# Destination terms from the projection, turned in 32x32 blocks, in a three-layer graph network on one core

### Which function is being tuned?

```python
# heads: xp = x @ W_proj;  xh = xp split into 8 heads of 32
a_src = einsum('bhnk,hk->bhn', xh, W_att[:, :k]);  a_dst = einsum('bhnk,hk->bhn', xh, W_att[:, k:])
scores = leaky_relu(a_src[:, :, :, None] + a_dst[:, :, None, :] + b_att, 0.2)     # then masked by A, softmax
out = relu(einsum('bhij,bhjk->bhik', att, xh));  x = layernorm(x + out)
# three times (l = 0, 1, 2):
si = x @ attn_w[l, :d];  sj = x @ attn_w[l, d:]
scores = leaky_relu(si[:, :, None] + sj[:, None, :] + attn_b[l], 0.2)             # masked by A or the diagonal
agg = softmax(scores) @ x;  h = layernorm(x + agg) * g1 + beta1
x = layernorm(h + gelu(h @ W1[l] + b1[l]) @ W2[l] + b2[l]) * g2 + beta2
# at the end: layernorm(x_in + x)
```

### What was edited?

The projection now produces the destination terms too (272 columns for 264), and the product with 8 output rows is gone. The terms of a group, 4 graphs x 8 heads, stand as 32 columns; VectorE turns them in four 32x32 blocks (128 partitions), adds the bias, and four DMAs store runs of 32 elements. The units' terms are turned and stored in the same way. x's turning moves a half to one step forward in a slot, and a first slot ahead for the early groups; other PSUM banks take it. The constants are prepared in three pieces, in different slots.

```diff
             def head_terms_out(k):
-                sp.wait_ge(s_xb_free, 3 * k + 3)
-                sp.dma_start(head_terms[k], rows0[:, :]).then_inc(s_rows_out, 16)
+                sp.wait_ge(s_terms0, k + 1)
+                for b in range(P // BL):
+                    sp.dma_start(head_terms[k].rearrange("h (g b i) -> b (h g) i", g=G, i=BL)[b],
+                                 terms0[b * BL:(b + 1) * BL, :]).then_inc(s_rows_out, 16)
...
             def unit_terms_through(k, l):
                 r = rank[k, l]
-                sp.wait_ge(s_sd, (r + 1) * G)
-                sp.dma_start(unit_terms[r].rearrange("(g p) -> p g", g=G), sd[:, r % 2, G:2 * G],
-                             allow_slow_non_contiguous=True)\
-                  .then_inc(s_sd_out, 16)
-                sp.wait_ge(s_sd_out, 16 * (r + 1))
+                sp.wait_ge(s_sdT, r + 1)
+                for b in range(P // BL):
+                    sp.dma_start(unit_terms[r].rearrange("(g b i) -> b g i", g=G, i=BL)[b],
+                                 endsT[b * BL:b * BL + G, r % 2, :]).then_inc(s_sd_out, 16)
+                sp.wait_ge(s_sd_out, 16 * (P // BL) * (r + 1))
...
             def project(...):
-                    mm = pe.matmul(project_bank(k, g)[:, 0:D + H], xT[:, d, c], wp[:, d, 0:D + H],
+                    mm = pe.matmul(project_bank(k, g)[:, 0:PW], xT[:, d, c], wp[:, d, :],
...
-            def dst_rows(k):
-                pe.wait_ge(s_xb_free, 3 * k + 2)
-                for d in range(KD):
-                    mm = pe.matmul(x_bank(k)[0:H, :], wp[:, d, D + H:PW], xT[:, d, :], start=d == 0, stop=d == KD - 1)
-                mm.then_inc(s_xb, 1)
...
             def slot(j):        # TensorE
                     if f == 4 and after:
+                        if xk is not None:
+                            pe.wait_ge(s_xb_free, KD * (xk + 1))
                         turn_norm(*after)
-                    if xk is not None:
-                        if f in (3, 4):
-                            turn_x(xk, f - 3, done[0] * H + done[2][-1] + 1)
-                        if f >= 4:
-                            project(xk, f - 4, batches_until(done[0], done[1] + 1))
-                        if f == 5:
-                            dst_rows(xk)
...
                     if now:
                         down(*now, f)
+                    if xk is not None:
+                        if f == 2:
+                            if after:
+                                pe.wait_ge(s_sum["n1"], rank[after] * G + G)
+                            turn_x(xk, 0)
+                            turn_x(xk, 1)
+                        if 3 <= f < 7:
+                            project(xk, f - 3, done[0] * H + done[2][-1] + 1)
...
+            def head_terms_ready(k):        # VectorE
+                dve.wait_ge(s_src, (k + 1) * G)
+                wait(dve, s_rows_out, 16 * (P // BL) * k)
+                dve.transpose(ends0_T[:, :], ends0[:, k % 2, 1, :, :].rearrange("p h g -> p (h g)")).then_inc(s_ends0_T, 1)
+                dve.wait_ge(s_ends0_T, k + 1)
+                dve.tensor_scalar(terms0[:, :], ends0_T[:, :], batt[:, 0:1], None, ALU.add).then_inc(s_terms0, 1)
...
+            def turn_dst(k, l):
+                r = rank[k, l]
+                dve.wait_ge(s_sd, (r + 1) * G)
+                dve.transpose(endsT[:, r % 2, :], ends[:, r % 2, :]).then_inc(s_sdT, 1)
...
             def slot(j):        # VectorE
                     for g in range(2, G):
                         src_dst(*latest, g)
+                    turn_dst(*latest)
+                if xk is not None:
+                    head_terms_ready(xk)
```

More of the change, by code:

```diff
@@ L93, in graph_network @@
     RX, RS, RE0, RE1, RW, RG = 8, 4, 2, 6, 6, 4
+    BL = 32
     HC = KH + 2
@@ L116, in graph_network @@
         bias1_part = sb("bias1_part", [P, NB])
-        batt = sb("batt", [H, 1])
+        batt_in = sb("batt_in", [P, H])
+        batt = sb("batt", [P, BL])
         attb = sb("attb", [P, L])
@@ L135, in graph_network @@
         xh = sb("xh", [P, 2, G, H, HC])
-        srcs = sb("srcs", [P, 2, G, H])
-        rows0 = sb("rows0", [H, NG])
+        ends0 = sb("ends0", [P, 2, 2, H, G])
+        ends0_T = sb("ends0_T", [P, BL])
+        terms0 = sb("terms0", [P, BL])
         w0 = sb("w0", [P, RW, NG])
@@ L146, in graph_network @@
         heads_out = sb("heads_out", [P, 2, 3 * G, KH])
-        sd = sb("sd", [P, 2, 2 * G])
+        sd = sb("sd", [P, 2, G])
+        ends = sb("ends", [P, 2, BL])
+        endsT = sb("endsT", [P, 2, BL])
         sd_waste = sb("sd_waste", [P, 4, D], BF16)
@@ L182, in graph_network, with x_bank @@
         down_bank = [V0, V0, V1, V1]
[L185 to L189, removed]
+        def x_bank(k, part):
+            return ([Z, V1] if k < TEAM else [V0, V1] if k == TEAM else [Z, T])[part]
         def project_bank(k, g):
-            return up_bank[g % 2] if k < TEAM else HO
+            return up_bank[g % 2] if k < TEAM else HB
         agg_bank = [Z, Z, T, T]
@@ L228, in graph_network @@
         s_ho_free = sem("heads_out_bank_read")
+        s_ends0_T = sem("head_ends_turned")
+        s_terms0 = sem("head_terms_ready")
         s_rows_out = sem("head_terms_stored")
         s_hd = [sem(f"head_terms_spread{i}") for i in range(RW)]
+        s_sdT = sem("unit_terms_turned")
         s_sd_out = sem("unit_terms_stored")
@@ L287, in graph_network @@
         blocks = [(l, k) for l in range(L) for k in range(KD)]
-        prepared_at = (FIRST + 1, 0, 1)
+        prepared_at = (FIRST + 1, FIRST + 1, FIRST + 2, FIRST + 3, 0, 1)
         def stage(b):
@@ L293, in weight_blocks @@
         def weight_blocks(j):
-            return [b for b, (l, k) in enumerate(blocks) if prepared_at[l] == j]
+            return [b for b in range(len(blocks)) if prepared_at[b] == j]
         def hT_read(n):
@@ L361, in head_terms_in @@
                 wait(sp, s_hb, n - RW + 1)
-                sp.wait_ge(s_rows_out, 16 * (k + 1))
+                sp.wait_ge(s_rows_out, 16 * (P // BL) * (k + 1))
                 sp.dma_start(w0[:, n % RW, :], all_partitions(head_terms[k, h], NG)).then_inc(s_hd[n % RW], 16)
@@ L444, in _ @@
                 .then_inc(s_rows, 16)
-            pool.dma_start(batt[:, :], b_att.rearrange("(h o) -> h o", o=1)).then_inc(s_batt, 16)
+            pool.dma_start(batt_in[:, :], all_partitions(b_att, H)).then_inc(s_batt, 16)
             pool.memset(ident[:, :], 0.0).then_inc(s_made, 1)
@@ L452, in _ @@
             pool.memset(xh[:, :, :, :, KH:HC], 1.0).then_inc(s_made, 1)
-            pool.wait_ge(s_made, 5)
+            pool.memset(ends[:, :, :], 0.0).then_inc(s_made, 1)
+            pool.wait_ge(s_made, 6)
             pool.affine_select(out=off_diag[:, :], in_=off_diag[:, :], compare_op=ALU.not_equal, fill=0.0,
@@ L465, in self_edges @@
             def self_edges(k):
-                pool.wait_ge(s_made, 6)
+                pool.wait_ge(s_made, 7)
                 pool.wait_ge(s_edge0, k + 1)
@@ L584, in xT_part @@
             def xT_part(k, part):
-                act.wait_ge(s_xb, 3 * k + part + 1)
+                act.wait_ge(s_xb, KD * k + part + 1)
                 act.activation(xT[:, :, part * D:(part + 1) * D],
[L587 to L594, removed]
+                               x_bank(k, part)[:, :].rearrange("p (k n) -> p k n", k=KD), ACT.Copy).then_inc(s_xb_free, 1)
             def xh_part(k, g):
@@ L599, in xh_part @@
                 act.activation(xh[:, k % 2, g, :, 0:KH], bank_[:, 0:D].rearrange("p (h c) -> p h c", c=KH), ACT.Copy)
-                act.activation(srcs[:, k % 2, g, :], bank_[:, D:D + H], ACT.Copy).then_inc(s_src, 1)
+                act.activation(ends0[:, k % 2, :, :, g], bank_[:, D:PW].rearrange("p (s h) -> p s h", s=2), ACT.Copy)\
+                   .then_inc(s_src, 1)
             def head_leaky(k, h):
@@ L609, in head_leaky @@
                     ins = act.activation(w0[:, n % RW, c], w0[:, n % RW, c], ACT.Prelu,
-                                         bias=srcs[:, k % 2, g, h:h + 1], alpha=SLOPE)
+                                         bias=ends0[:, k % 2, 0, h, g:g + 1], alpha=SLOPE)
                 ins.then_inc(s_hw, 1)
@@ L666, in first_slot @@
                     xT_part(xk, 1)
-                    head_rows(xk)
                     for g in range(G):
                         xh_part(xk, g)
+                    xT_part(xk + 1, 0)
+                    xT_part(xk + 1, 1)
                     head_leaky(xk, 0)
@@ L676, in first_slot @@
                     headT(k, 2 * q)
[L677 to L687, removed]
+                    if q < 2 and xk < TEAM:
+                        xh_part(xk, 2 * q)
+                        xh_part(xk, 2 * q + 1)
+                    if q == 3 and xk + 1 < TEAM:
+                        xT_part(xk + 1, 0)
+                        xT_part(xk + 1, 1)
                     if q == 1 and later:
@@ L733, in slot @@
                             nT_part(*after, part)
```

(128 more changed lines are left out.)

6 lines of the change are left out of this document (1 added, 5 removed).

### What did one profiled run look like?

The page is one execution under the profiler, slowest core; times in us unless marked ns, Lnnn a source line. Parts: engine busy times, 40 slices in busy tenths (PEclk is TensorE's granted clock), DMA queues, the critical chain, the costliest instruction groups (busy, mean ns, idle before and its releaser), DMA issues.

```text
span 1875.9 us, 27475 instructions
## 1 busy us (share of the span) xinstructions
PE 1709.7 (91%) x8417; PEld 1429.3 (76%) x8417; DVE 1294.8 (69%) x4893; ACT 1045.7 (56%) x2510; POOL 845.2 (45%) x1000
## 2 busy tenths in 40 slices
PE   4776598989999999989999999999999999999995
PEld 3665487878778788878878787877878788888884
DVE  3545377675859887576768888575777878667676
ACT  3656455656665665665565666566567553444431
POOL 2211236443645534454454554454454454545563
PEclk8665699999999999999999999999999999999998
DMA  5222120111111111111100111110101101000001
GB/s 206 92 74 72 56 55 8 41 40 41 35 34 36 40 52 51 40 35 42 39 24 24 50 50 59 46 35 24 39 24 40 35 18 33 8 12 12 6 6 45
DMA packets 81972, 78.83 MB, mean 42 GB/s; under 512 B 29577, under 2 KB 57505, under 8 KB 81825
## 3 DMA queue, kind: packets, MB, share of 16 engines
q1 hardware_dynamic: 81280, 76.53, 14.2%
q10 hardware_dynamic: 416, 0.52, 0.1%
q0 software_dynamic: 128, 0.02, 0.0%
HBM read 68.31 MB, written 8.75 MB: 41 GB/s over the span
## 4 chain that ended last, share of the span: by engine, by line
PE 53%; ACT 18%; DVE 14%; issue 7%; DMA 6%; POOL 2%; ACTq 0%; POOLq 0%; DVEq 0%; SPq 0%
PE bank L897 19%; ACT w L619 6%; PE bank L769 6%; PE bank L770 6%; PE bank L771 6%; PE bank L842 4%; DMA unit_terms<-sd 3%; PE bank L861 3%; DVE w L1057 3%; ACT w L609 2%; PE bank L810 2%; PE bank L829 2%; ACT w L642 2%; ACT L659 2%; ACT L642 2%
## 5 line engine op out<-in xcount | busy, mean ns | idle before, releaser
L897 PE MATMUL bank<-w,gelu 128*128 128x256 f32 x3072 | 732.2, 381 | 3.4 <-DVE xs L1181 3.3
L897 PEld LDWEIGHTS bank<-w,gelu 128*128 128x128 f32 x3072 | 571.8, 190 | 91.1 <-issue 9.4
L659 ACT ACTIVATE gelu<-bank,bias 128x512 f32<-128x512 f32 x384 | 263.3, 686 | 597.5 <-PE bank L771 595.4
L769 PE MATMUL bank<-nT_hi,w_hi 128*128 128x512 f32 x768 | 373.7, 487 | 34.3 <-ACT gelu L659 22.2
L770 PE MATMUL bank<-nT_lo,w_hi 128*128 128x512 f32 x768 | 306.4, 399 | 0.0
L771 PE MATMUL bank<-nT_hi,w_lo 128*128 128x512 f32 x768 | 304.8, 397 | 0.0
L476 POOL TENSOR_TENSOR rstd_n<-vareps_n,half_neg 128x4 f32<-128x4 f32 x96 | 108.1, 1126 | 382.7 <-DVE vareps_n L1112 382.7
L1057 DVE CUSTOM_DVE_ANT_0 w<-w,edge 128x128 f32<-128x128 f32 x704 | 214.1, 359 | 58.0 <-DMA w<-unit_terms 29.4
L500 POOL TENSOR_TENSOR xs<-xs,gamma 128x256 f32<-128x256 f32 x192 | 151.3, 788 | 143.0 <-PE bank L870 142.9
L769 PEld LDWEIGHTS bank<-nT_hi,w_hi 128*128 128x128 f32 x768 | 146.2, 190 | 79.6 <-ACT gelu L659 36.5
L619 ACT ACTIVATE w<-w,top,edged 128x128 f32<-128x128 f32 x512 | 203.1, 481 | 0.0
(11 more groups left out here) (104 smaller groups left out, 2439.7 us busy)
## 6 DMA issues: line engine op xcount, KB each, us to landing
w<-head_terms SPq DMA_DIRECT2D x128, 256.0 KB, 4.0
w<-unit_terms SPq DMA_DIRECT2D x48, 256.0 KB, 4.6
xin<-in_x_dram SPq DMA_DIRECT2D x16, 512.0 KB, 7.3
out_dram<-xs SPq DMA_DIRECT2D x16, 512.0 KB, 3.1
adj_in<-in_adj_dram SPq DMA_DIRECT2D x16, 256.0 KB, 6.7
w<-in_L_gnn_W_dram SPq DMA_DIRECT2D x3, 1024.0 KB, 8.2
xs<-in_L_gnn_W_dram SPq DMA_DIRECT2D x4, 512.0 KB, 7.3
xin<-in_L_gnn_W_dram SPq DMA_DIRECT2D x2, 512.0 KB, 8.7
```

What stands on the lines that cost most here:

```text
L659: act.activation(gelu[:, e % RG, :], up_bank[f % 2][:, :], ACT.Gelu, bias=bias1[:, l * FT + f:l * FT + f + 1]).then_inc(s_g, 1)
L769: pe.matmul(dst, a_hi, b_hi, start=first, stop=False)
L897: mm = pe.matmul(half(down_bank[g], g), gelu[:, e % RG, c], w2[:, l, f, :], start=f == 0 and g % 2 == 0, stop=f == FT - 1 and g % 2 == 1)
```

### How fast was the old version?

| what | value |
|---|---|
| median of 3 runs | 1886.58 us (1884.12 to 1890.84) |
| profiled execution | 1877.65 us, span 1875.9 us |
| TensorE busy | 1709.7 us, 91% |
| VectorE busy | 1294.8 us, 69% |
| ScalarE busy | 1045.7 us, 56% |
| GpSimd busy | 845.2 us, 45% |
| granted TensorE clock, mean | 0.951 |

### Did it help?

The edit saved 1.6% of the run time.

The changed kernel takes 1855.63 us (median of 4 runs, 1854.72 to 1855.97); the kernel before took 1885.35 us in the same comparison. The ratio is 0.984, with a 95% interval of 0.9813 to 0.9867. The prediction was 1847 us with a range of 1828 to 1868.

What follows compares the result with a forecast made beforehand. TensorE's instructions were taken to set the pace from 250 to 1550 us, and a chain passing from engine to engine the first 250 us. Gains of 19 + 20 = 39 us gave 1847.5 us; predicted 1847, range 1828 to 1868.

Steps and rivals of the forecast that it cites:

- The faster unit stores: First 250 us: two element-by-element stores, 8.20 and 8.06 us, become 3.5 us each, gaining 9 us; later nothing counted.
- its 19 us after the start: From 250 to 1550 us: removed product takes 20.71 us, extra projection columns give back 1.5 to 2; 19 us gained.
- the way to a slower kernel: 12 later groups: waits for ScalarE's x copies and last projection's copy stall TensorE 3 us each; 1904 us; slower 0.08.
- The 20 us forecast for the start: First 250 us: product 9, constants about 6, unit stores 9 us gained, less 4 us for VectorE's projection waits.
- VectorE's preparation of constants: Early chain, 76.48 until 82.5 us: the constants' pieces take about 6 us there and go to later places.
- The product, the earlier projections and VectorE's wait: First 250 us: product's 14.67 us go, counted 9 as first store awaits four projections; VectorE's waits cost 4 in all.

### Why was the prediction right in its total and wrong in its parts?

- **The main cause.** The gain comes from the units' destination terms being stored in runs of 32 elements instead of one element at a time. With this alone in the kernel before, it took 1859.9 us instead of 1888.0; the whole change took 1855.6 us; with the whole change except this, it took 1898.1 us. SyncE issues the load of these terms, and what stands behind it in its queue, when the store has landed: a median of 8.3 to 9.1 us after the store's issue with single elements, 2.2 us with runs. VectorE's masked maximum of the scores waited for that load 15 to 19 times per execution, 29 to 48 us in all, and with runs no wait for it is listed. The rest of the change brings 19 us at the start and loses 15 us later, in the slots of the pipeline that take a group's heads.
- **The faster unit stores were not counted beyond the start: the worst step.** The prediction counted the store only in the first 250 us (9 us, which measured 6 in the changed kernel and 8.5 to 11 in the kernel before; a store in runs, put at 3.5 us, took 2.2) and set the later slots at nothing because TensorE is 95% busy there. Yet one slot in three, the one ahead of a heads slot, was 33.7 to 37.5 us long. With runs nine of the twelve take 33.7 or 33.8 us, and all twelve together 8 us less than in one trace of the kernel before and 17 us less than in another. A pace set by TensorE two slots out of three doesn't hold for the third.
- **The product with 8 output rows goes, and its 19 us after the start were not gained: this step failed.** The slots that take a group's heads grew from 39.0 to 39.7 or 41.3 us. Their first projection waits 1.86 us for ScalarE's copy of x, which stands behind a head's and a unit's leaky parts (the ScalarE instructions of the leaky ReLU), and in 6 of 11 the granted clock fell after it (0.79 over 8 us). With these two copies put first in ScalarE's queue the slots take 37.6 us and the kernel 1822.7 us, so 33 us were lost here. The product's price itself was right: the eleven slots then take 20 and 18 us less than in the two traces of the kernel before. I had named ScalarE's copies behind the leaky part as the way to a slower kernel, at 3 us in each of 12 groups (there are 11 such slots); I looked for the wait at the norm's turning, and it came at the projection.
- **The 20 us forecast for the start were 6 too few, and of wrong parts.** Measured to the second unit's aggregation product, which came at 235.8 us and now comes at 209.5, they are 26 us. VectorE's preparation of constants, put at 6 us because it stood in the chain that ends last, is worth nothing in the changed kernel: with them put back in one piece it takes 1855.1 us, and TensorE, with projections that were moved there, is busy for 5.76 of their 6.05 us. The product, the earlier projections and VectorE's wait, put at 5 us net, are worth 20 us or more: with the store by elements and the constants in one piece both put back into the changed kernel, the aggregation product still comes at 215.5 us instead of 235.8. Which of them brings it is open, as no run parts them.
- **Why the total fitted.** By luck: from the first trace of the kernel before to that of the changed one the start gains 26 us and the later waits for the store 9, and the heads slots lose 13, where I had 20, 0 and 19 gained: 22 us for 39. The traced execution of before was 8 us under the median that it is compared with (1877.65 for 1885.35), which makes the 30 us measured. The range held by offsetting errors.

The Trainium skill, page "DMA: Bandwidth & Descriptors", section "Rules for kernel authors", says that a non-contiguous last dimension becomes one descriptor per element and should be rearranged. The trace agrees: with the store in runs alone the packets under 512 bytes fell from 29577 to 5768, by 23809, and 48 stores of 512 elements less 48 of 16 runs are 23808. The page "VectorE: DVE Perf Modes", section "The three transpose paths", says that VectorE turns 32x32 blocks only, each by itself. That is what makes four stores of it, one for each block of 32 partitions: the turning took 0.21 us for each unit here, and the four DMAs were issued in 1.3 us.

### What carries over to other kernels?

A store of single elements that another engine reads back is worth replacing even where its bytes are nothing: look at the time from its issue to the dependent load, at what else stands behind that load in the same queue, and at the slots of uneven length, not at the busy share. When an instruction moves forward on one engine, move what serves it forward on the other engine's queue as well; here this was worth 33 us. And when one part of a change moves a DMA back in a queue, price the DMAs behind it again: the slow store cost 28 us at its old place and 42 at the new one.

### What did the runs show that I had not expected?

- A wait of 1.86 us on TensorE was at times enough to bring the granted clock down to its lower level for the stretch behind it: 6 of the 11 slots with heads show it in the changed kernel, with about 1.6 us more each (41.3 for 39.7), and none with the wait gone. Why these six and not the others was not tried.
- The kernel before ran from 1877.65 to 1897.34 us, the changed one from 1854.72 to 1855.97 in its four runs. A single trace of a kernel that spreads so can be 10 us from its median. Two traces of the kernel before are 15.1 us apart: 11.3 stand where the units' store is waited for, 4.8 lie ahead of the first such store (a slot that was longer in the first trace takes some off again). So the store accounts for a good part of the spread, not for all; with the copies of x put first, where the store is in runs, the spread was 6.7 us again, which is not explained.
- Constants that stood for 6 us in the chain that ended last cost nothing when they were put back into the changed kernel, where TensorE was busy for 5.76 of their 6.05 us and waited 1.11 us behind them. So the chain had another path of nearly the same length there. In the kernel before, with less for TensorE to do beside them, it waited 3.18 us behind them, and their price was not tried.
